# Two adder layers of a fused conv kernel: box sums of images 2 and 3, and the quantiser's weight copies, moved to the switch to the second chunk

## What was changed

VectorE forms the box sums of images 0 and 1 alone ahead of the first chunk. Its wait for all eight copied banks is gone, and so are the weight copies there. Between the chunks it does the weight copies (layer 0 only) and then the box sums of images 2 and 3, where it did only that of image 3. TensorE gets a wait for the weight copies before it opens the second chunk of layer 0, as that chunk reuses their banks.

```diff
@@ Quantiser.dve_weights
                 for i, w in enumerate((W1, W2)):
                     block_weights(v, w, PS[:, 4 + 2 * i:6 + 2 * i, :]...)
-                v.drain()
+                v.drain().then_inc(self.q_sb, 1)
@@ adder_layer, TensorE
                         for ch in range(NB // CHUNK):
                             banks = range(CBANK * ch, CBANK * ch + CBANK)
                             t.wait_ge(c_sb, CBANK * ch + CBANK)
+                            if quantiser and ch:
+                                t.wait_ge(quantiser.q_sb, 2)
                             for k in banks:
                                 t.matmul(bank(k), WSUM[layer][:, :], ...)
@@ adder_layer, VectorE
                         if quantiser:
                             quantiser.dve(v)
-                        for b in range(NB - 1):
+                        for b in range(CHUNK):
                             box_sum(b)
-                        v.wait_ge(c_sb, NBANK)
-                        if quantiser:
-                            quantiser.dve_weights(v)
                         for ch in range(NB // CHUNK):
                             if ch:
-                                box_sum(NB - 1)
+                                if quantiser:
+                                    quantiser.dve_weights(v)
+                                for b in range(CHUNK * ch, CHUNK * ch + CHUNK):
+                                    box_sum(b)
                             with v.Fori(0, 3, 1) as ty:
```

## The computation

```python
def _adder3x3(x, w):                      # x (8, 64, 32, 32), w (64, 64, 3, 3)
    patches = ...                         # the 9 shifted views of the padded x, (N, H, W, C*9)
    def per_co(wc):
        return -jnp.sum(jnp.abs(patches - wc), axis=-1)
    ...
out = _adder3x3(_conv3x3(x, conv1_w, stride=1), add1_w)
out = jax.nn.relu(_bn_train(out, bn1_g, bn1_b))
out = _adder3x3(_conv3x3(out, conv2_w, stride=1), add2_w)
out = _bn_train(out, bn2_g, bn2_b)
return jax.nn.relu(out + x)

def quantize_weight(w, w_bit):            # third block, its two 3x3 weights
    n = 2.0 ** w_bit - 1.0
    wt = jnp.tanh(w)
    wt = wt / (2.0 * jnp.max(jnp.abs(wt))) + 0.5
    return 2.0 * ste_round(wt * n) / n - 1.0
```

## The kernel as it stood

| | |
|---|---|
| timed runs | 3878.17, 3881.11, 3880.95 us |
| span of the profiled execution | 3878.7 us (its own device time isn't listed apart) |
| busy share of the span | TensorE 82%, VectorE 79%, ScalarE 75%, GpSimd 23% |
| ScalarE's maps (L1588) | 984, 1873.8 us busy, 37.1 us idle before them |
| VectorE's maps (L1644, L1651) | 1128 and 384, 1370.1 and 476.4 us busy |
| TensorE's matmuls on maps (L1535) | 1845.0 us busy, 62.3 us idle before them |
| the four operations of a box sum (L1618, L1620, L1622, L1624) | 1291, 1293, 1228 and 1227 ns, 8 times each |
| the quantiser's weight copies on VectorE (L1303) | 4, 3.0 us in all, after a wait of 3.11 us on TensorE |
| ScalarE's other waits in layer 0, chunk 0 | 1.23 us at 671.90, then 1.17 and 1.35, 1.03 and 1.35 at the two ends of a 44-row pass |
| ScalarE's waits in the second chunks | only the pairs at the ends of a pass (1.04 and 1.35, 1.03 and 1.34) |
| last chunk-0 map of VectorE / of ScalarE | layer 0: 1112.78 / 1114.62 us; layer 1: 2133.39 / 2135.19 us |

### Its profile

One profiled execution on the slowest core, in us unless ns is written; L12 is line 12 of the kernel. 1 busy time (PEld: TensorE's weight loads), 2 busy tenths in 40 slices (PEclk: granted clock), 3 DMA queues, 4 the chain that ended last, 5 costly groups with the idle time before them and its releaser, 6 DMA issues. The chain is left out here.

```text
span 3878.7 us, 60473 instructions
## 1 busy us (share of the span) xinstructions
PE 3162.5 (82%) x23158; PEld 1230.7 (32%) x23158; DVE 3063.5 (79%) x3298; ACT 2905.2 (75%) x2967; POOL 907.0 (23%) x975
## 2 busy tenths in 40 slices
PE   3777649999999999999999999997476776776665
PEld 2555424233333333323333333332122222222212
DVE  5888667999999999699999999993566666656555
ACT  0777424999999999589999999991466656556564
POOL 1100000000000000000000000000777777777775
PEclk7667668999999999999999999998677777887677
DMA  2200000000000000000000000001113123222211
GB/s 48 105 1 1 1 3 1 1 2 2 1 1 1 2 2 1 1 1 2 1 2 1 1 2 1 2 1 33 52 53 74 53 61 72 57 62 65 58 53 43
DMA packets 117243, 89.66 MB, mean 23 GB/s; under 512 B 96496, under 2 KB 98064, under 8 KB 116956
## 3 DMA queue, kind: packets, MB, share of 16 engines
q0 software_dynamic: 28672, 58.78, 5.3%
q1 hardware_dynamic: 80124, 25.52, 2.9%
q10 hardware_dynamic: 8160, 1.35, 0.2%
HBM read 65.60 MB, written 19.96 MB: 22 GB/s over the span
## 5 line engine op out<-in xcount | busy, mean ns | idle before, releaser
L1588 ACT ACTIVATE adder_layer_Z<-adder_layer_CP,AN 128x2048 f32 x984 | 1873.8, 2010 | 37.1 <-PE PS L1535 36.3
L1535 PE MATMUL PS<-adder_layer_Z,c_adder_out 128*32 128x512 f32 x16896 | 1845.0, 594 | 62.3 <-ACT adder_layer_Z L1588 33.7
L1644 DVE TENSOR_SCALAR adder_layer_Z<-adder_layer_CP,AW 128x2048 f32 x1128 | 1370.1, 1281 | 35.5 <-PE PS L1535 31.6
L1535 PEld LDWEIGHTS PS<-adder_layer_Z,c_adder_out 128*32 128x32 f32 x16896 | 642.8, 110 | 1264.3 <-issue 1201.3
L2065 POOL DMA_INDIRECT sampler_G<-neighbours,sampler_IDX x896 | 854.4, 954 | 342.0 <-issue 272.7
L1651 DVE SCALAR_TENSOR_TENSOR adder_layer_Z<-adder_layer_CP,AW,adder_layer_Z 128x1024 f32<-128x1024 f32 x384 | 476.4, 1282 | 33.5 <-issue 33.5
L2343 ACT ACTIVATE sampler_HY<-PS,G_hat 128x512 f32<-128x512 f32 x512 | 308.5, 685 | 226.2 <-PE PS L2222 140.4
L2231 PE MATMUL PS<-sampler_HXM,G_spread 32*128 32x512 f32 x128 | 97.2, 848 | 196.3 <-DVEq L2148 195.7
L2115 DVE TENSOR_TENSOR sampler_G<-sampler_G,PS 128x1792 f32<-128x1792 f32 x64 | 129.4, 2021 | 156.4 <-DMA sampler_G<-neighbours,sampler_IDX 152.3
L2345 ACT ACTIVATE sampler_HY<-sampler_HY 128x2048 f32<-128x2048 f32 x128 | 244.5, 1910 | 9.3 <-issue 0.7
L1492 POOL MEMSET adder_layer_CP<- 128x4624 f32 x2 | 7.9, 3954 | 1022.9 <-POOLq L1487 1022.7
(11 more groups left out here) (390 smaller groups left out, 2734.6 us busy)
## 6 DMA issues: line engine op xcount, KB each, us to landing
sampler_G<-neighbours,sampler_IDX POOLq DMA_INDIRECT x896
neighbours<-top_k_zero SPq DMA_DIRECT2D x16, 578.0 KB, 7.2
neighbours<-sampler_HT SPq DMA_DIRECT2D x232, 32.0 KB, 1.9
X<-in_x SPq DMA_DIRECT2D x8, 256.0 KB, 6.0
out<-X SPq DMA_DIRECT2D x8, 256.0 KB, 3.3
neighbours<-sampler_HT ACTq DMA_DIRECT2D x24, 32.0 KB, 2.1
P<-in_L_conv_conv_w SPq DMA_DIRECT2D x4, 144.0 KB
P<-in_L_conv_add_w SPq DMA_DIRECT2D x4, 144.0 KB
```

What stands on the lines that cost most here:

```text
L1535: mm = t.matmul(PS[32 * j:32 * j + 32, k, :], K["adder_out"][:, 32 * i:32 * i + 32], Z[:, r % SLOTS, j, c:c + BANK], start=False, stop=Fal ...
L1588: op = a.activation(z(r, j), seen(ch, ty, tx), ACT.Relu, bias=ANf[:, weight(ty, tx, j, i)])
L1644: op = v.tensor_scalar(z(r, j), seen(ch, ty, taps[0]), AWf[:, weight(ty, taps[0], j, i)], 0.0, ALU.subtract, ALU.max)
```

## Expected

ScalarE was taken to set the pace inside a chunk, except at the two layer starts, where VectorE is late. The terms -2.7 - 5.7 + 1 = -7.4 us gave 3873.5 us, range 3868.5 to 3877.5 us.

## Timing with the edit

The edit hardly moved the run time (-0.18%).

The kernel after takes 3872.59 us (median of 17 runs, 3870.39 to 3875.03) against 3879.61 us before (17 runs, 3878.17 to 3882.25): 7.0 us less, a ratio of 0.9982 with a 95% interval of 0.9974 to 0.9989.

What follows compares the result with a forecast made beforehand.

Steps and rivals of the forecast that it cites:

- ScalarE sets the pace inside a chunk: Inside a chunk ScalarE's maps run back to back, with waits of a microsecond at the ends of a pass.
- Start of layer 1: First chunk of layer 1: VectorE's maps begin some 10 us earlier, TensorE's 6.61 and ScalarE's 5.68 us waits go; gain 5.7 us.
- Start of layer 0: First chunk of layer 0: TensorE, held until 644.3, starts only 1.4 us earlier; the 1.23 us wait goes; gain 2.7 us.
- Switch to the second chunk of layer 1: Between the chunks of layer 1: VectorE restarts 9.4 us after, in time; nothing is lost.
- Switch to the second chunk of layer 0: Between layer 0's chunks: ScalarE loses half a microsecond, up to 3 more if TensorE's first row slows; summed as 1 us.
- The strongest way to no gain: Second chunks: VectorE has no slack, its later restarts (8.5 and 5.4 us) are paid in full, making 3886.5 us.

## Looking back

### Why the prediction was right, and which term was off

The forecast was 7.4 us less, 3873.5 us; measured were 7.0 us less, 3872.59 us. The main cause of the gain is the start of layer 1. There VectorE waited 4.78 us for the last copied banks, then formed a third box sum, and so began its first maps 4.96 us after ScalarE. TensorE stood still for 6.61 us waiting for them, ScalarE used up its three slots and stood still for 5.68 us. With the box sum moved behind the chunk ScalarE doesn't wait there, and the chunk takes 472.97 instead of 479.07 us. With the change made in layer 1 alone the kernel took 3874.21 us, ratio 0.9986 (0.9977 to 0.9995); in layer 0 alone it took 3878.11 us, ratio 0.9997 (0.9988 to 1.0006). The terms of the sum came out as 3.1 and 6.1 us gained and 2.6 us lost, where 2.7, 5.7 and 1 were forecast: the two gains were larger by 0.8 us together and the loss by 1.6. These errors partly cancel, so that the sum came nearer than its last term did; that much is luck.

Point by point:

- ScalarE sets the pace inside a chunk, and what counts is its stand-still at a layer's start. Right. ScalarE's idle time before its maps fell by 6.0 us (37.1 to 31.1), and its four chunks took 6.55 us less in sum.
- Start of layer 1, 5.7 us gained, since VectorE's maps begin 10 us earlier. Right in kind and nearly in size: 6.10 us. The head start was more than needed. With VectorE's old wait for all copied banks put back, its maps began 0.05 us after ScalarE's instead of 5.1 before, and the kernel took 3872.77 us, as after.
- Start of layer 0, 2.7 us gained, because TensorE is held by the quantiser's turns and the weight sums and VectorE's early start isn't used. Right: 3.09 us, ScalarE's wait there is 8.62 us instead of 10.14, a later wait of 1.23 us is gone, and VectorE itself stood still for 6.31 us. What is left as its source is the move of the weight copies, though no run moved them alone: with the third box sum put back ahead of this chunk it took 481.67 us, and with the old wait put back 481.63, both as in the kernel after (481.69).
- Switch to the second chunk of layer 1, nothing lost. Right: VectorE's maps restart 0.15 us before ScalarE's, and the chunk takes 473.10 us against 473.07.
- Switch to the second chunk of layer 0, a loss of half a microsecond, up to 3 more if TensorE's row slows, entered in the sum as 1 us. This term was mis-sized: it is 2.61 us. VectorE restarts 2.95 us after ScalarE (1122.51 against 1119.56), as forecast, but two things were underrated. TensorE, after 5.19 us without work, was granted a clock of 0.74 and 0.83 in the two windows of 4 us from 1124 us that hold its first row, and the wait came to 2.40 us instead of 0.5. And counting only the first row was the larger fault: with five more matmuls that kept TensorE busy up to that row, it took its 3.64 us at full clock, the wait fell to 0.90 us, but a second of 1.25 us came 22 us later and the chunk took 475.60 us all the same. VectorE's 3 us of lateness were paid over several rows, until it had caught up.
- The strongest way to no gain, that VectorE's later restarts (8.5 and 5.4 us) are paid in full in the second chunks, didn't come. Of the two delays only 2.6 and 0 us were paid, because in the kernel before VectorE had begun 5.9 us ahead of ScalarE at both switches (1118.48 against 1124.42 in layer 0).

Lateness against loss, in one view, "late" being VectorE's first map less ScalarE's and the loss the chunk's length less 473.0 us:

| chunk | late, us | loss, us |
|---|---|---|
| before, start of layer 0 | +12.2 | 11.8 |
| before, start of layer 1 | +4.96 | 6.1 |
| after, switch of layer 0 | +2.95 | 2.7 |
| the old wait put back, start of layer 1 | +0.05 | 0.0 |
| after, switch of layer 1 | -0.15 | 0.1 |
| third box sum of layer 0 put back, switch of layer 0 | -2.4 | 0.1 |
| after, start of layer 1 | -5.1 | 0.0 |

The start of layer 0 in the kernel after (late by 0.7, loss 8.7) and with the third box sum put back (late by 6.1, loss 8.7) aren't in the table: there TensorE is the late one. For the same reason the 11.8 us of the first line aren't what VectorE's lateness was worth: with 11.4 us of it gone, 3.1 came back.

The excess at the start of layer 1 before, 6.1 us for 4.96, goes with TensorE's slow first row: with seven more matmuls that kept TensorE busy up to that row, ScalarE's waits at the start came to 2.91 and 1.61 us, 1.2 less than the 5.68 (the chunk as a whole didn't get shorter, as the same matmuls brought waits further on, which the last section shows). The trace of before shows the clock beside it (columns: window, length, busy time of PE, PEld, DVE, ACT and POOL, PEclk, DMA share, GB/s):

```profile
1656.00:1660.00 4.00, 2.21 (x6) 0.65 (x4) 3.78 (x4) 3.88 (x3) 0.00 (x0) 1.00 0.00 0
1660.00:1664.00 4.00, 0.00 (x0) 0.00 (x0) 3.44 (x4) 4.00 (x4) 0.00 (x0) 0.95 0.00 0
1664.00:1668.00 4.00, 3.18 (x16) 0.79 (x20) 3.79 (x4) 1.70 (x1) 0.00 (x0) 0.50 0.02 4
1668.00:1672.00 4.00, 4.00 (x32) 1.06 (x28) 4.00 (x4) 0.62 (x1) 0.00 (x0) 0.70 0.00 0
```

TensorE ran nothing from 1660 to 1664 us, and the row that followed was granted 0.50, which is 1.2 GHz of 2.4. The Trainium skill, in "TensorE: Matmul & The Clock Gate", section "What's actually happening", says that the clock gate passes half of the pulses to an idle array and that activity releases it. The trace agrees, with 0.50 behind the stand-still and 1.00 ahead of it.

One part of the change worked against it: in layer 0 the third box sum fitted into VectorE's own stand-still at the start, and moving it brought only the loss at the switch. With that box sum put back ahead of the first chunk the kernel took 3869.35 us, ratio to before 0.9974 (0.9964 to 0.9983), and the wait at the switch was gone.

### What to carry to other kernels

Where three engines are loaded alike, read for each stage which one begins its first item last, and move work off that engine only there: in this kernel 4.96 us of lateness cost 6.1 us, while being 5 us early instead of level earned nothing. Before work is moved to a switch, compare the slack there with the whole of what is moved (5.9 us of slack took 5.4 us for nothing, and charged 2.6 us for 8.5), and count a late engine's debt over the rows until it has caught up, not only for the first. Filler matmuls that keep TensorE's clock up pay little of a debt that another engine owes: they took 1.2 us off ScalarE's waits of 5.68 us at the start of layer 1, and 0.1 us off the chunk at the switch of layer 0.

### What the runs showed that was not expected

A few more instructions of TensorE moved waits in loops that they aren't part of. In the kernel after, with five more matmuls at the switch of layer 0, the first chunk of layer 1 took 477.44 instead of 472.97 us in the run that was traced. TensorE, at the start of the chunk's second pass, in the kernel after and then in that one:

```profile
1815.76 1.91 PE L1537 MATMUL PS<-adder_layer_Z,c_adder_out 128*32 128x512 f32 x13 [1.51 <-DVE adder_layer_Z L1646]
1818.91 11.36 PE L1537 MATMUL PS<-adder_layer_Z,c_adder_out 128*32 128x512 f32 x104 [1.25 <-issue]
```

```profile
1817.98 1.02 PE L1538 MATMUL PS<-adder_layer_Z,c_adder_out 128*32 128x512 f32 x3 [1.30 <-DVE adder_layer_Z L1647]
1821.18 9.19 PE L1538 MATMUL PS<-adder_layer_Z,c_adder_out 128*32 128x512 f32 x68 [2.18 <-issue]
```

Both stand still with nothing that the profile shows to wait for, one after 13 matmul records for 1.25 us, the other after 3 for 2.18 us, and ScalarE then lost 2.07 us there and 1.89 us at the third pass. TensorE's granted clock in windows of 2 us behind the stand-still (columns: window, length, PE busy, PEclk, DMA share, GB/s), in the kernel after and then in that one:

```profile
1818.00:1820.00 2.00, 1.08 (x12) 1.00 0.00 0
1820.00:1822.00 2.00, 2.00 (x24) 1.00 0.04 8
```

```profile
1820.00:1822.00 2.00, 0.82 (x5) 0.81 0.00 0
1822.00:1824.00 2.00, 2.00 (x16) 0.50 0.04 8
1824.00:1826.00 2.00, 2.00 (x20) 0.84 0.00 0
```

In the kernel after the clock stays at 1.00; with the five matmuls it falls to 0.50, that is to 1.2 GHz, once TensorE has stood still for 1.30 and 2.18 us with 1.02 us of work between. In the kernel before, with seven more matmuls at the start of layer 1, ScalarE lost 3.10 and 2.06 us at the two later passes of that chunk. There TensorE stands still in one piece ahead of the second pass:

```profile
1825.08 5.25 PE L1536 MATMUL PS<-adder_layer_Z,c_adder_out 128*32 128x512 f32 x24 [4.72 <-DVE adder_layer_Z L1652]
```

and its granted clock is 0.66 and 0.50 in the two windows of 4 us from 1822 us. So the extra loss goes with a longer stand-still and rows at the lower clock behind it; how much of it is due to each, no run separates. All chunks show a pair of waits of ScalarE of about 1.0 and 1.35 us at each of their two later passes, about 19 us in all, which the change left alone.

The place and the length of such a stand-still shifted with instructions inserted ahead of it; where it comes from isn't settled. The Trainium skill, in "Runtime: NRT & Kernel Launch", section "Instruction fetch mechanics", says that a taken branch whose target isn't among the pages held must fetch it first. A fetch that goes with the pass's jump back could look like this, but no run here separates it from other causes.
